# Fused residual GNN layer on one TensorE: biases added in PSUM for the last half stream, and a merge into one set of columns

**Profile.** One profiled execution on the slowest core, in us unless ns is written; L12 is line 12 of the kernel. 1 busy time (PEld: TensorE's weight loads), 2 busy tenths in 40 slices (PEclk: granted clock), 3 DMA queues, 4 the chain that ended last, 5 costly groups with the idle time before them and its releaser, 6 DMA issues.

```text
span 416.7 us, 5520 instructions
## 1 busy us (share of the span) xinstructions
PE 405.4 (97%) x1922; PEld 337.8 (81%) x1922; DVE 240.3 (58%) x339; ACT 209.5 (50%) x276; POOL 28.4 (7%) x27
## 2 busy tenths in 40 slices
PE   7999999999999999999999999999999999999992
PEld 3888888888888888888888888888888888898981
DVE  2886574952659255690666807484275934568134
ACT  4775575623575146730667208562367514672262
POOL 0000100010000300021000200003000040002000
PEclk9999999999999999999999999999999999999996
DMA  7999965570747617384355815558065660800000
GB/s 238 377 389 377 382 235 177 200 280 1 254 150 253 200 47 255 119 308 127 102 200 189 299 66 188 173 188 303 4 236 167 244 209 28 265 13 27 25 2 26
DMA packets 25260, 76.27 MB, mean 183 GB/s; under 512 B 3168, under 2 KB 7648, under 8 KB 25248
## 3 DMA queue, kind: packets, MB, share of 16 engines
q1 hardware_dynamic: 24048, 72.17, 50.1%
q0 software_dynamic: 1200, 3.93, 2.4%
HBM read 73.99 MB, written 2.10 MB: 183 GB/s over the span
## 4 chain that ended last, share of the span: by engine, by line
PE 95%; DMA 1%; ACT 1%; DVE 1%; SPq 1%; issue 0%
PE agg L454 25%; PE agg L456 25%; PE agg L455 25%; PE agg L466 3%; PE agg L471 3%; PE agg L476 3%; PE layer L503 3%; PE layer L500 3%; PE layer L501 2%; PE merged L515 2%; DMA adj_raw<-adj_tiles 1%; PE merged L517 1%; SPq L176 0%; ACT h_hi L267 0%; DVE h_lo L348 0%
## 5 line engine op out<-in xcount | busy, mean ns | idle before, releaser
L454 PE MATMUL agg<-adj_hi,x_hi 128*128 128x512 f32 (+1 forms) x488 | 183.5, 376 | 0.0
L456 PE MATMUL agg<-adj_hi,x_lo 128*128 128x512 f32 (+1 forms) x488 | 183.3, 376 | 0.0
L455 PE MATMUL agg<-adj_lo,x_hi 128*128 128x512 f32 (+1 forms) x488 | 183.2, 375 | 0.0
L333 DVE TENSOR_TENSOR adj_lo<-adj_raw,adj_hi 128x1024 fp32r<-128x1024 f32 x128 | 150.7, 1222 | 17.4 <-ACT adj_hi L238 16.5
L238 ACT ACTIVATE adj_hi<-adj_raw 128x1024 fp32r<-128x1024 f32 (+1 forms) x128 | 127.3, 1058 | 12.3 <-DMA adj_raw<-adj_tiles 9.2
L454 PEld LDWEIGHTS agg<-adj_hi,x_hi 128*128 128x128 f32 x488 | 91.8, 188 | 16.9
L455 PEld LDWEIGHTS agg<-adj_lo,x_hi 128*128 128x128 f32 x488 | 91.8, 188 | 16.9
L456 PEld LDWEIGHTS agg<-adj_hi,x_lo 128*128 128x128 f32 x488 | 91.8, 188 | 16.8
L348 DVE TENSOR_TENSOR h_lo<-h,h_hi 128x512 fp32r<-128x512 f32 (+1 forms) x51 | 33.7, 661 | 62.3 <-ACT h L269 62.3
L340 DVE SCALAR_TENSOR_TENSOR h_lo<-agg,scale,h_hi 128x512 fp32r<-128x512 f32 (+1 forms) x17 | 12.2, 720 | 83.2 <-ACT h_hi L261 83.2
L267 ACT ACTIVATE h_hi<-layer,bias 128x512 fp32r<-128x512 f32 (+1 forms) x48 | 32.3, 672 | 53.4 <-PE layer L503 53.4
(11 more groups left out here) (41 smaller groups left out, 190.1 us busy)
## 6 DMA issues: line engine op xcount, KB each, us to landing
adj_raw<-adj_tiles SPq DMA_DIRECT2D x127, 512.0 KB, 4.6
x_raw<-x SPq DMA_DIRECT2D x32, 128.0 KB, 5.5
resid<-x POOLq DMA_DIRECT2D x8, 256.0 KB, 5.2
out<-normed POOLq DMA_DIRECT2D x7, 256.0 KB, 4.5
adj_raw<-adj_tiles SPq DMA_DIRECT2D x2, 256.0 KB, 2.9
w_raw<-w_in_out SPq DMA_DIRECT2D x1, 512.0 KB, 7.6
out<-normed SPq DMA_DIRECT2D x2, 128.0 KB, 2.3
bm_rows<-bm SPq DMA_DIRECT2D x1, 64.0 KB, 6.2
```

The lines of the kernel that those rows point to most:

```text
L333: nc.vector.tensor_tensor(adj_lo[:, u % RING, :], adj_raw[:, u % RING, :], adj_hi[:, u % RING, :].bitcast(F32), ALU.subtract).then_inc(adj ...
L454: nc.tensor.matmul(agg[s][:, at], xh, ah, start=kt == 0, stop=False)
L455: nc.tensor.matmul(agg[s][:, at], xh, al, start=False, stop=False)
L456: mm = nc.tensor.matmul(agg[s][:, at], xl, ah, start=False, stop=kt == KT - 1)
```

**Timings so far.**

| what | value |
|---|---|
| median of 3 runs | 419.59 us (418.23, 420.71, 419.59) |
| span of the profiled execution | 416.7 us (its own time isn't listed apart from the three) |
| TensorE busy | 405.4 us (97%) |
| VectorE, ScalarE, GpSimd busy | 240.3, 209.5, 28.4 us |
| TensorE's last aggregation matmul ends | 402.95 us |
| right half, layers 0, 1, 2 end on TensorE | 404.42, 406.19, 407.97 us |
| last merge matmul ends, last LayerNorm instruction ends | 410.26, 413.37 us |
| in the last LayerNorm: statistics of two tiles, their aggregation, root on ScalarE, reciprocal | 0.49, 0.25, 0.29, 0.16 us |
| granted clock of TensorE | 1.00 up to 410 us |

**Computes.**

```
ax1 = adj @ x;  ax2 = adj @ x2                 # adj 4096x4096, x and x2 4096x128, fp32
h   = ax + (1 + eps[0]) * ax                   # for each branch b
for i in range(3):  h = relu(h @ W_b[i].T + b_b[i])     # 128x128 weights
merged = concatenate((h1, h2), axis=1) @ Wm.T + bm      # 256 -> 128
out = layernorm(x + merged, axis=-1)           # eps 1e-5, no affine part
```

**Patch.** For the right half of branch 1 in the last chunk, the bias is put into the layer's bank by two matmuls (a bias row, split in two parts, against a tile of ones) before the layer's three. ScalarE then reads the bank once (Relu into `h_hi`), and VectorE makes `h_lo` in one instruction, max(bank, 0) - `h_hi`, from PSUM. The last chunk's merge uses three 128-column matmuls for each tile and branch, all into one set of columns, and VectorE adds the residual once; branch 0's part of the right tiles is multiplied earlier, among the layers, and branch 1's `h_hi` part ahead of the `h_lo` part. VectorE's order changes in the end: the low tiles are normalized before the high tiles' residual is added. At the beginning, GpSimd clears a tile and loads the three bias rows, and ScalarE and VectorE split it.

```diff
         scale = sb("scale", [P, BRANCHES])
         ln_eps = sb("ln_eps", [P, 1])
         bm_rows = sb("bm_rows", [P, 1, D])
+        bias_raw = sb("bias_raw", [P, LAYERS, D])
+        bias_split = sb("bias_split", [P, LAYERS, 2, D], F32R)
+        ones = sb("ones", [P, C // 2], F32R)
         h = sb("h", [P, BRANCHES, C])
         h_hi = sb("h_hi", [P, BRANCHES, C], F32R)
         h_lo = sb("h_lo", [P, BRANCHES, C], F32R)
...
                 pool.dma_start(out_rows[bass.ds(c, 1)].rearrange("a m q d -> (a m) q d"), normed[:, :, :]
                                ).then_inc(stored, 16)
 
+            nc.gpsimd.memset(bias_raw[:, :, :], 0.0).then_inc(bias_zeroed, 1)
+            pool.wait_ge(bias_zeroed, 1)
+            pool.dma_start(bias_raw[0:1, :, :], bias_rows_2.rearrange("(a l) d -> a l d", a=1)
+                           ).then_inc(bias_loaded, 16)
             pool.wait_ge(bm_loaded, 16)
             residual(0)
             with pool.Fori(1, CHUNKS) as c:
...
                 nc.scalar.activation(h[:, b, at], bank[:, at], ACT.Relu, bias=bias[:, b, l:l + 1]
                                      ).then_inc(h_ready[s], 1)
 
+            def relu_of_biased(s, at, l):
+                b, bank = branch[s], layer_bank(LAST, s, l)
+                act.wait_ge(layer_done[s], l + 1)
+                nc.scalar.activation(h_hi[:, b, at], bank[:, at], ACT.Relu).then_inc(h_hi_ready[s], 1)
+
             def deviation(tiles, stats_count):
                 act.wait_ge(mean_var_ready, stats_count)
                 nc.scalar.activation(std[:, tiles], mean_var[:, tiles, 1], ACT.Sqrt, bias=ln_eps[:, :]
...
                 if g == GROUPS - 1:
                     act.wait_ge(w_loaded, 16)
                     nc.scalar.activation(w_split[:, :, 0, :], w_raw[:, :, :], ACT.Copy).then_inc(w_hi_ready, 1)
+            act.wait_ge(bias_loaded, 16)
+            nc.scalar.activation(bias_split[:, :, 0, :], bias_raw[:, :, :], ACT.Copy).then_inc(bias_hi_ready, 1)
             act.wait_ge(small_loaded, 32)
             act.wait_ge(scale_ready, 1)
             with act.Fori(1, LAST) as c:
...
             relu(LAST, *left, 1)
             split_agg(LAST, *right)
             relu(LAST, *left, 2)
-            relu(LAST, *right, 0)
-            relu(LAST, *right, 1)
-            relu(LAST, *right, 2)
+            relu_of_biased(*right, 0)
+            relu_of_biased(*right, 1)
+            relu_of_biased(*right, 2)
             deviation(slice(0, Q // 2), LAST * Q + Q // 2)
             deviation(slice(Q // 2, Q), CHUNKS * Q)
 
...
                 dve.wait_ge(h_ready[s], count(s, c, LAYERS, l + 1))
                 nc.vector.tensor_tensor(h_lo[:, b, at], h[:, b, at], h_hi[:, b, at].bitcast(F32), ALU.subtract
                                         ).then_inc(h_lo_ready[s], 1)
+
+            def split_biased(s, at, l):
+                b, bank = branch[s], layer_bank(LAST, s, l)
+
+                dve.wait_ge(h_hi_ready[s], l + 2)
+                nc.vector.scalar_tensor_tensor(h_lo[:, b, at], bank[:, at], 0.0, h_hi[:, b, at].bitcast(F32),
+                                               ALU.max, ALU.subtract).then_inc(h_lo_ready[s], 1)
+
+            def add_residual_once(c, tiles, n):
+
+                dve.wait_ge(merge_done, n + 1)
+                dve.wait_ge(resid_ready, c + 1)
+                nc.vector.tensor_tensor(y[:, tiles, :], merged[:, tiles.start, :, :], resid[:, tiles, :], ALU.add
+                                        ).then_inc(y_ready, 1)
 
             def add_residual(c, tiles, n):
 
...
 
             nc.vector.memset(warm[:, :].bitcast(F32), 0.0).then_inc(warm_ready, 1)
             nc.vector.memset(ln_eps[:, :], LN_EPS).then_inc(ln_eps_ready, 1)
+            nc.vector.memset(ones[:, :].bitcast(F32), 1.0).then_inc(ones_ready, 1)
             for g in range(GROUPS):
                 split_group(0, g)
                 if g == GROUPS - 1:
+                    dve.wait_ge(bias_hi_ready, 1)
+                    nc.vector.tensor_tensor(bias_split[:, :, 1, :], bias_raw[:, :, :],
+                                            bias_split[:, :, 0, :].bitcast(F32), ALU.subtract
+                                            ).then_inc(bias_lo_ready, 1)
                     dve.wait_ge(w_hi_ready, 1)
                     nc.vector.tensor_tensor(w_split[:, :, 1, :], w_raw[:, :, :], w_split[:, :, 0, :].bitcast(F32),
                                             ALU.subtract).then_inc(w_lo_ready, 1)
...
             split_layer(LAST, *left, 1)
             split_agg(LAST, *right)
             split_layer(LAST, *left, 2)
-            split_layer(LAST, *right, 0)
-            split_layer(LAST, *right, 1)
-            add_residual(LAST, low, LAST)
-            split_layer(LAST, *right, 2)
+            split_biased(*right, 0)
+            split_biased(*right, 1)
+            add_residual_once(LAST, low, LAST)
             row_stats(low, LAST)
             dve.wait_ge(stats_ready, LAST * Q + low.stop)
+            split_biased(*right, 2)
             aggregate_stats(low)
-            add_residual(LAST, high, CHUNKS)
+            normalize(LAST, low, LAST)
+            add_residual_once(LAST, high, CHUNKS)
             row_stats(high, CHUNKS)
             dve.wait_ge(stats_ready, CHUNKS * Q)
             aggregate_stats(high)
-            normalize(LAST, low, LAST)
             normalize(LAST, high, CHUNKS)
 
         @block.tensor
...
                 if done:
                     mm.then_inc(merge_done, 1)
 
+            def bias_into(s, at, l):
+                bank = layer_bank(LAST, s, l)
+                nc.tensor.matmul(bank[:, at], bias_split[:, l, 0, :], ones[:, :], start=True, stop=False)
+                nc.tensor.matmul(bank[:, at], bias_split[:, l, 1, :], ones[:, :], start=False, stop=False)
+
+            def run_biased_layer(s, at, l):
+                w = branch[s] * LAYERS + l
+                w_hi, w_lo = w_split[:, w, 0, :], w_split[:, w, 1, :]
+                b, bank = branch[s], layer_bank(LAST, s, l)
+                pe.wait_ge(h_hi_ready[s], l + 1)
+                nc.tensor.matmul(bank[:, at], w_lo, h_hi[:, b, at], start=False, stop=False)
+                nc.tensor.matmul(bank[:, at], w_hi, h_hi[:, b, at], start=False, stop=False)
+                pe.wait_ge(h_lo_ready[s], l + 1)
+                nc.tensor.matmul(bank[:, at], w_hi, h_lo[:, b, at], start=False, stop=True
+                                 ).then_inc(layer_done[s], 1)
+
+            def merge_hi(q, s, begins=False):
+
+                b, cols = branch[s], slice(q * P, (q + 1) * P)
+                w = BRANCHES * LAYERS + b
+                into = merged[:, q // 2 * 2, q % 2, :]
+                nc.tensor.matmul(into, h_hi[:, b, cols], w_split[:, w, 0, :], start=begins, stop=False,
+                                 skip_group_check=True)
+                nc.tensor.matmul(into, h_hi[:, b, cols], w_split[:, w, 1, :], start=False, stop=False,
+                                 skip_group_check=True)
+
+            def merge_lo(q, s):
+                b, cols = branch[s], slice(q * P, (q + 1) * P)
+                w = BRANCHES * LAYERS + b
+                return nc.tensor.matmul(merged[:, q // 2 * 2, q % 2, :], h_lo[:, b, cols], w_split[:, w, 0, :],
+                                        start=False, stop=b == BRANCHES - 1, skip_group_check=True)
+
             def chunk(c, groups):
 
                 for g in groups:
...
             multiply(*right, tail[4:6])
             run_layer(LAST, *left, 1)
             multiply(*right, tail[6:]).then_inc(agg1_last_done[1], 1)
+            pe.wait_ge(ones_ready, 1)
+            pe.wait_ge(bias_lo_ready, 1)
+            bias_into(*right, 0)
             run_layer(LAST, *left, 2)
-            run_layer(LAST, *right, 0)
-
+            pe.wait_ge(h_lo_ready[BR0], LAST * SPLITS + SPLITS)
             pe.wait_ge(y_ready, LAST)
-            merge(LAST, slice(0, 1), (BR0, BR1), done=False)
-            run_layer(LAST, *right, 1)
-            merge(LAST, slice(1, Q // 2), (BR0, BR1))
-            run_layer(LAST, *right, 2)
-            merge(LAST, slice(Q // 2, Q), (BR0, BR1_RIGHT))
+            merge_hi(2, BR0, begins=True)
+            run_biased_layer(*right, 0)
+            bias_into(*right, 1)
+            merge_hi(3, BR0)
+            merge_lo(2, BR0)
+            merge_lo(3, BR0)
+            run_biased_layer(*right, 1)
+            bias_into(*right, 2)
+            for q in range(Q // 2):
+                merge_hi(q, BR0, begins=q == 0)
+                merge_lo(q, BR0)
+            pe.wait_ge(h_lo_ready[BR1], LAST * SPLITS + SPLITS)
+            for q in range(Q // 2):
+                merge_hi(q, BR1)
+                mm = merge_lo(q, BR1)
+            mm.then_inc(merge_done, 1)
+            run_biased_layer(*right, 2)
+            pe.wait_ge(h_hi_ready[BR1_RIGHT], SPLITS)
+            for q in range(Q // 2, Q):
+                merge_hi(q, BR1_RIGHT)
+            pe.wait_ge(h_lo_ready[BR1_RIGHT], SPLITS)
```

(11 more changed lines are left out.)

**Outcome.** New time over old: 0.9969, so close to no change.

| | before | after |
|---|---|---|
| median | 419.13 us (20 runs, 417.63 to 420.71) | 417.67 us (20 runs, 416.59 to 419.36) |
| span of the profiled execution | 416.7 us | 415.6 us |
| end of the last aggregation matmul | 402.95 us | 403.04 us |
| end of the last LayerNorm instruction | 413.37 us | 412.42 us |
| between the two ("tail" below) | 10.42 us | 9.38 us |

The ratio is 0.9969, 95% interval 0.9957 to 0.9981: 0.3% faster, which is less than the half per cent that the forecast set as its bound, but outside the noise. The spans differ by 1.1 us, the tails by 1.04 us. A ratio here is drawn from the runs of both kernels, without a single slow one of 586.87 us, and can differ a little from the quotient of the medians. A tail is read from one profiled execution of each kernel.

What follows compares the result with a forecast made beforehand. The prediction took TensorE to bound the kernel up to 402.95 us, then a chain from engine to engine. Its terms, 1.9 - 0.4 - 0.65, gave a gain of about 0.85 us: 418.7 us, range 417.5 to 420.0.

Steps and rivals of the forecast that it cites:

- the half per cent: Whole kernel: time stays within 0.5% of before, chance 0.84; faster by more 0.11, slower by more 0.05.
- Each hand-over loses 0.33 us: After the last aggregation matmul: each of three layers' hand-overs gets 0.33 us shorter, 1.0 us in all.
- The last merge is 0.45 us shorter, and one addition of 0.45 us goes: Kernel's end: fewer merge matmuls behind the last low part save 0.45 us, one residual addition fewer saves 0.45 us.
- 14 matmuls between layers 1 and 2 cost 0.4 us: Between layers 1 and 2: matmuls take about 1.65 us where about 1.3 us is free; layer 2 ends 0.4 us later.
- Normalizing the low tiles early costs 0.65 us net: Kernel's end: VectorE's low-tile work loses 0.9 us, against about 0.25 us delay before; net give-back 0.65 us.
- The beginning stays hidden: Kernel's start: bias split delays chunk 1's first units about 0.8 us, to about 49 us, hidden by chunk 0 until 51.5.
- The other side, a stop of TensorE at chunk 0's end for 1 to 3 us: Chunk 0's end: delay not hidden, later loads, TensorE stops 1 to 3 us, about 421 us; slower by over 0.5%: 0.05.
- TensorE is busy without a gap from the start: Up to 402.95 us: TensorE was taken to be busy without a gap.

**Why the forecast held, and which of its terms were off.**

The forecast was 418.7 us, a gain of 0.85 us from a short sum at the end of the kernel; 417.67 us was measured, ratio 0.9969 (0.9957 to 0.9981). From the end of the last aggregation matmul to the end of the last LayerNorm instruction, the tail below, the traces show 9.38 us instead of 10.42 us, 1.04 us less. The medians of 20 runs differ by more, 1.46 us; the last store landed 0.2 us sooner, and the rest isn't explained by the traces. The forecast also started from 419.59 us, the median of three runs, which is 0.46 us above the 419.13 us of 20 runs.

**The main cause is the shorter hand-over between the right half's layers.** With biased layers alone (bias in PSUM, one ScalarE and one VectorE instruction a layer) and merge, additions and order as before, the tail was 9.12 us instead of 10.42 us, and the ratio 0.9965 (0.9952 to 0.9978), as much as the whole change. Loading and splitting the bias rows alone gave 1.0001, and matmuls that only kept TensorE busy gave 0.9998. That the hand-over is worth more than the merge and the single addition is read from the tails, 1.30 us against 0.73 us, one execution each. The times don't rank the two: the new merge and the single addition with the old hand-over gave 0.9959 (0.9947 to 0.9972), and 0.9987 (0.9969 to 1.0006) with matmuls added that keep TensorE busy.

Point by point; a step is the time from the start of one layer's high part to the start of the next layer's:

- *Each hand-over loses 0.33 us* (0.37 us of ScalarE's second reading, less 0.04 us for VectorE's dearer instruction). The mechanism is right, the size was off: with the biased layers alone the second step was 1.32 us instead of 1.77 us, 0.45 us less. The forecast priced the new instructions by forms that carry an operand with one value per partition. Without it ScalarE's instruction takes 0.384 us instead of 0.474 us, and VectorE's takes 0.424 us from PSUM, like the 0.426 us of the old subtraction in SBUF, where the form with the scale takes 0.484 us. The Trainium skill, ScalarE: Activation LUTs, section What ACT_TABLE_LOAD costs, says that each such pointer operand adds about 93 ns to an ACTIVATE; the trace agrees, with 90 ns here. In the change itself the last low part is done 0.99 us after the start of its high part, where it was 0.86 us with the biased layers alone, because VectorE now does the low tiles' statistics first (until 408.35 us).
- *The last merge is 0.45 us shorter, and one addition of 0.45 us goes.* Both held. From the last low part's end to the last merge matmul's end it was 0.97 us and is 0.50 us (408.79 to 409.29); from the start of the high tiles' first addition to their statistics it was 0.92 us and is 0.45 us.
- *14 matmuls between layers 1 and 2 cost 0.4 us.* The direction held, but the step was worked out wrongly. The 1.3 us that the forecast set against the matmuls is what the old hand-over leaves (406.19 to 407.52 us before), though it had just counted the hand-over as 0.33 us shorter. Measured after the change it is 0.88 us (405.83 to 406.71), and the 14 matmuls take 1.54 us. The step is 1.93 us with them and 1.32 us with only the six that the hand-over alone has, 0.61 us. Since the free step was forecast as 1.45 us, the two misses nearly cancel, which is luck: both steps together were forecast as 3.30 us, and took 3.25 us.
- *Normalizing the low tiles early costs 0.65 us net.* It costs 0.46 us: the high tiles' addition waited 0.75 us for VectorE, and about 0.25 us of that comes back, since the low tiles' normalizing no longer stands among the high tiles' last instructions. With the old order the tail was 8.92 us instead of 9.38 us.
- *The beginning stays hidden.* In the median it does: the beginning alone gave 1.0001. But chunk 1's first units came 1.4 us later (ready at 50.5 us instead of 49.1 us) and not 0.8 us; VectorE's bias split makes up about 0.5 us of that, and in this execution chunk 0's last unit was already split 0.8 us later than before (43.59 instead of 42.78 us). TensorE was busy on chunk 0 until about 51.4 us. (That TensorE is busy without a gap from the start isn't quite so: before the change it waits for 1.4 us at the very start and for 1.0 us before 10.42 us. No term of the sum hangs on it.)
- *The other side, a stop of TensorE at chunk 0's end for 1 to 3 us,* didn't happen in the profiled execution of the change, which lost 0.1 us there. A smaller stop did happen in two other kernels with the same beginning: 0.4 us with the biased layers alone and 0.6 us with the matmuls that only keep TensorE busy. Its path wasn't the later loads that the forecast named, but the PSUM bank of branch 0's aggregate, which VectorE, late in part for the bias split, had not finished reading.

The parts don't add up. The hand-over alone takes 1.30 us off the tail, and the merge with its single addition alone, at the upper clock, 0.73 us, 2.03 us in all; both together with the old order take 1.50 us, and the early normalizing gives back 0.46 us of it: 1.04 us. Most of the missing 0.5 us is TensorE: the step that the hand-over shortens to 1.32 us is filled up again to 1.93 us by the merge's matmuls, of which the merge alone, with the long hand-over, had paid only 0.16 us. Another 0.14 us is VectorE, which does the low tiles' statistics ahead of the last low part when both are in place.

What stays open: the time of the merge alone, 0.9959 without filling matmuls and 0.9987 with them. In the profiled execution of the first the granted clock fell in the middle of the tail, the tail wasn't shorter (10.50 us), and the gain was in the last store, which landed 1.9 us after its issue instead of 2.9 us; whether that holds in its other runs wasn't tried. And that the early normalizing costs anything is read from the traces alone (8.92 against 9.38 us), as the two ratios, 0.9953 (0.9938 to 0.9969) and 0.9969 (0.9957 to 0.9981), overlap.

**What to carry to other kernels.**

In a chain of short instructions from engine to engine, a bias added by matmuls pays twice: the second reading of PSUM goes, and so does the bias operand of the first. Matmuls that are moved into a hand-over are free only up to its length, so shorten the hand-over first and count again what still fits; here 14 of them, at 0.11 us each, made a step of 1.32 us, from one layer's high part to the next, into one of 1.93 us. Don't put work of an engine ahead of the chain's next instruction because that engine seems idle: look at when the chain's operand comes (0.5 us later) and how long the work takes (1.3 us with its trip to ScalarE: the low tiles' aggregation starts at 408.80 us and their normalizing ends at 410.12 us). Small work at the start of a kernel can be on the path too, if it delays the engine that has to read a PSUM bank free: here the margin was about 0.1 us, and in two of the kernels tried TensorE stopped for 0.4 and 0.6 us.

**What the runs showed of the hardware.**

- In the tail TensorE works in short pieces, and the granted clock fell from its upper level (2.4 GHz) to the lower (1.2 GHz) at about 406.9 us in the profiled run with the merge alone. TensorE had been busy for 0.68 us of the microsecond from 405 us and for all of the next. Before the change it was also busy for 0.68 us from 405 us, and there the clock stayed up until 410.2 us, so what made the difference isn't shown. After the fall 128-column matmuls went from 0.11 to 0.21 us apart. With matmuls added to the kernel before that only keep TensorE busy, the mean clock of a run rose from between 0.987 and 0.993 to between 0.994 and 0.998, and the median went from 418.79 to 418.60 us, which is no measurable gain.
- 0.11 us is the distance of two 128-column matmuls with their weight loads at the upper clock, hardly less than the 0.12 us of 256-column ones, so splitting the merge's 256 columns into two matmuls adds almost one whole matmul of time. The Trainium skill, TensorE: Matmul & The Clock Gate, section Wait — 56ns, not 53.3ns?, gives 55.6 ns for back-to-back 128-column matmuls at the upper clock; here, where every matmul has a weight load of its own, the trace shows twice that.
- The last 128 KB store landed 2.6 to 2.9 us after its issue in seven of the eight kernels' traces, and 1.9 us in the other (the merge alone without filling matmuls). In the packets of the trace of before, an 8 KB packet of the instruction queue takes 0.76 us during that store, and nine store packets come one by one behind all the others; in the six other traces with a slow store the instruction packet takes 0.72 to 0.82 us. Where the store was quick, it took 0.31 us and started when the store was nearly through. That the one causes the other wasn't tested.
